# A four-layer recurrent kernel: bias written into the banks by ScalarE, states straight into the histories, GpSimd's work of a slot after its cell sum

### Which function is being tuned?

```python
# layer 0, each step t
a = x[t] @ Wx + b + h @ Wh
i, f, o, g = sigmoid(a[:, :D]), sigmoid(a[:, D:2*D]), sigmoid(a[:, 2*D:3*D]), tanh(a[:, 3*D:])
c = f * c + i * g
h = o * tanh(c)
# layer 3, each step t, z = output of layer 2
gate = sigmoid(h3 @ Wh.T + z[t] @ Wz.T + b)
h3 = tanh(h3 * (1 - alpha) + gate * z[t])
# each layer: x = x + layer(x)   (layer 2: x + base products + low rank products, on top of x)
```

### Which lines change?

ScalarE copies the bias from SBUF into each bank once VectorE has turned it (p_fig) or once its sigmoid is made (p_og), and TensorE waits for that where it made bias products. TensorE's side products move ahead of the input products. ScalarE's tanh of the cell goes to SBUF; VectorE writes h of layer 0 straight into its history in SBUF, ScalarE the tanh of layer 3, which is its state, into the other; z is read where it lies; the copies of h and z go, and their PSUM bank takes `og` instead. GpSimd's stop after `b_sum` goes: all its work of a slot stands behind `cp_new`, apart from the first two windows of a chunk. The histories are now ordered by step, then by tile.

```diff
-        stage = sb("stage", 2 * PIECE)
-        z3 = stage[:, 0:2 * S * W1]
-        hist3 = stage[:, 2 * S * W1:4 * S * W1]
+
+        RINGC = 2 * S * W1
+        HIST0, HIST3, Z3, WIN0 = W1, W1 + RINGC, W1 + 2 * RINGC, W1 + 3 * RINGC
+        WIN = KT * (HALO + C)
+        stage = sb("stage", WIN0 + 2 * WIN)
+        tanhc = stage[:, 0:W1]
+        hist0, hist3, z3 = (stage[:, a:a + RINGC] for a in (HIST0, HIST3, Z3))
+        win = stage[:, WIN0:WIN0 + 2 * WIN]
...
-        p_hx, p_cpg = pb("p_tanhc_h_h3_z"), pb("p_c_pre_g")
-        hx, cpg = p_hx[:, 0:4 * W1], p_cpg[:, 0:3 * W1]
+        p_ol, p_cpg = pb("p_o_one_leak_gate"), pb("p_c_pre_g")
+        og, cpg = p_ol[:, 0:4 * W1], p_cpg[:, 0:3 * W1]
...
+        def slot_at(first, q, t):
+            return first + (q * S + t) * W1
+
+        def pair(a, b):
+
+            return stage[:, a:2 * b - a].rearrange("p (x w) -> p x w", x=2)[:, :, 0:W1]
+
+        def parts_at(a, b, lo, hi):
+
+            if hi - lo == 2:
+                return pair(a, b)
+            at = b if lo else a
+            return stage[:, at:at + W1].rearrange("p (x w) -> p x w", x=1)
...
                     if slot:
-                        pool.wait_ge(b_sum, n + 1)
+                        pool.wait_ge(cp_new, n + 1)
                     if s in (0, 1) and has_mid(c):
                         window(c, p, 2 + s)
-                    conv_adds(c, adds[:1])
-
-                    if slot:
-                        pool.wait_ge(cp_new, n + 1)
-                    conv_adds(c, adds[1:])
+                    conv_adds(c, adds)
...
+            def preset(bank, lo, hi, done):
+                at = SMALL["bias"].start
+                nc.scalar.activation(bank[:, lo % NA:lo % NA + hi - lo], sp[:, at + lo:at + hi], ACT.Copy).then_inc(done, 1)
+
+            act.wait_ge(banks_open, 1)
+            preset(p_a, 0, NA, a_bias)
+            preset(p_b, NA, NA + NB, b_bias)
...
+                cn, _, sn = after(c, p, s)
+                next_l0, next_l3 = has_l0(cn), has_l3(cn, sn)
                 if l0:
+                    if next_l0:
+                        act.wait_ge(a_turn, n + 1)
+                        preset(p_a, 0, NA, a_bias)
                     act.wait_ge(a_sum, n + 1)
                     nc.scalar.activation(fi[:, :], gsa[:, 0:2 * W1], ACT.Sigmoid).then_inc(fi_sig, 1)
                     nc.scalar.activation(cpg[:, 2 * W1:3 * W1], gsa[:, 2 * W1:3 * W1], ACT.Tanh).then_inc(g_tanh, 1)
                 if l0 or l3:
                     act.wait_ge(b_sum, n + 1)
-                    og_v, hx_v = parts_of(og, 4), parts_of(hx, 4)
+                    og_v = parts_of(og, 4)
                     x = slice(0 if l0 else 3, 4 if l3 else 1, 3)
                     src = gsb[:, 0 if l0 else W1:2 * W1 if l3 else W1].rearrange("p (x w) -> p x w", w=W1)
                     nc.scalar.activation(og_v[:, x], src, ACT.Sigmoid).then_inc(og_sig, 1)
-                if has_l3(*after(c, p, s)[::2]):
-                    cn, pn, sn = after(c, p, s)
-                    if l3:
-                        act.wait_ge(hlgz_done, g3 + 1)
-                    q, t = l3_at(pn, sn)
-                    if t == 0:
-                        act.wait_ge(x3_done, KT * (cn - 2))
-                    zat = (q * S + t) * W1
-                    nc.scalar.activation(hx[:, 3 * W1:4 * W1], z3[:, zat:zat + W1], ACT.Copy).then_inc(z_taken, 1)
-                if l0 or l3:
+                    if next_l0 or next_l3:
+                        preset(p_b, NA, NA + NB, b_bias)
+                    q, t = l3_at(p, s)
+                    if l3 and t == 0 and not (isinstance(c, int) and c < 5):
+                        act.wait_ge(out_stored, 16 * (c - 4))
                     act.wait_ge(cp_new, n + 1)
-                    x = slice(0 if l0 else 2, 3 if l3 else 1, 2)
                     src = cpg[:, 0 if l0 else W1:2 * W1 if l3 else W1].rearrange("p (x w) -> p x w", w=W1)
-                    nc.scalar.activation(hx_v[:, x], src, ACT.Tanh).then_inc(cp_tanh, 1)
-                if l0 or l3:
-                    act.wait_ge(h_split, 2 * n + 4)
-                if l0:
-                    nc.scalar.activation(step_cols(hist0, p, s), kb(hx, W1), ACT.Copy).then_inc(h_kept, 1)
-                if l3:
-                    q, t = l3_at(p, s)
-                    if t == 0 and not (isinstance(c, int) and c < 5):
-                        act.wait_ge(out_stored, 16 * (c - 4))
-                    nc.scalar.activation(step_cols(hist3, q, t), kb(hx, 2 * W1), ACT.Copy).then_inc(h3_kept, 1)
+                    nc.scalar.activation(parts_at(0, slot_at(HIST3, q, t), 0 if l0 else 1, 2 if l3 else 1), src,
+                                         ACT.Tanh).then_inc(cp_tanh, 1)
...
-                    if not first:
-                        pe.wait_ge(a_turn, n + 1)
-                    for j in range(KT):
-                        mm(rows(p_a, j, 0, NA), sel_s[:, j * J:(j + 1) * J], bias_s[:, 0:NA], start=True, stop=False,
-                           skip_group_check=True)
+                    pe.wait_ge(a_bias, 1 if first else n + 2)
                     for a in (1, 0):
                         for k in range(KT):
                             for j in range(KT):
                                 mm(rows(p_a, j, 0, NA), x_stat(pn, k, sn), gates(wx, a, k, j, 0, NA), start=False,
                                    stop=False, skip_group_check=True)
                 if l0 or l3:
-                    if not first:
-                        pe.wait_ge(b_turn, n + 1)
-                    for j in range(KT):
-                        mm(rows(p_b, j, 0, NB), sel_s[:, j * J:(j + 1) * J], bias_s[:, NA:NA + NB], start=True,
-                           stop=False, skip_group_check=True)
+                    pe.wait_ge(b_bias, 1 if first else n + 2)
...
+            mm(p_a[:, 0:NA], wh[0][:, 0:P], wh[0][:, 0:NA], start=True, stop=True)
+            mm(p_b[:, 0:NB], wh[0][:, 0:P], wh[0][:, 0:NB], start=True, stop=True).then_inc(banks_open, 1)
             input_products(0, 0, 0, True)
 
             def body(c, p):
                 for s in range(S):
                     state_products(c, s)
+                    side_products(c, s)
                     input_products(c, p, s, False)
-                    if s in L2_AT:
...
-                og_v, hx_v, mm_v = parts_of(og, 4), parts_of(hx, 4), parts_of(mm_, 4)
+                og_v, mm_v = parts_of(og, 4), parts_of(mm_, 4)
                 lo, hi = (0 if l0 else 1), (2 if l3 else 1)
+                q, t = l3_at(p, s)
+                h0_at, h3_at, z_at = slot_at(HIST0, p, s), slot_at(HIST3, q, t), slot_at(Z3, q, t)
+                h3_old = slot_at(HIST3, q if t else 1 - q, (t - 1) % S)
                 if l0:
                     dve.wait_ge(a_mm, n + 1)
                     nc.vector.transpose(tza[:, :], p_a[:, 0:NA]).then_inc(a_turn, 1)
                     tt(mm_v[:, 0:3:2], parts_of(fi, 2), parts_of(cpg, 3)[:, 0:3:2], ALU.mult).then_inc(fcig_done, 1)
                 if l3:
                     dve.wait_ge(og_sig, n + 1)
-                    dve.wait_ge(z_taken, g3 + 1)
-                    tt(mm_v[:, 1:4:2], og_v[:, 2:4], hx_v[:, 2:4], ALU.mult).then_inc(hlgz_done, 1)
+                    if t == 0:
+                        dve.wait_ge(x3_done, KT * (c - 2))
+                    tt(mm_v[:, 1:4:2], og_v[:, 2:4], pair(h3_old, z_at), ALU.mult).then_inc(hlgz_done, 1)
                     dve.wait_ge(hlgz_done, g3 + 1)
                 if l0:
                     dve.wait_ge(fcig_done, n + 1)
                 if l0 or l3:
                     dve.wait_ge(og_sig, n + 1)
                     dve.wait_ge(cp_tanh, n + 1)
-                    x = slice(2 * lo, 2 * hi - 1, 2)
                     tt(h_v[:, lo * KT:hi * KT, 1, :].rearrange("p (x k) b -> p x k b", k=KT),
                        og_v[:, lo:hi].rearrange("p x (k b) -> p x k b", b=B),
-                       hx_v[:, x].rearrange("p x (k b) -> p x k b", b=B), ALU.mult).then_inc(h_split, 1)
+                       parts_at(0, h3_at, lo, hi).rearrange("p x (k b) -> p x k b", b=B), ALU.mult).then_inc(h_split, 1)
                     if l0:
-                        tt(hx[:, W1:2 * W1], og[:, 0:W1], hx[:, 0:W1], ALU.mult).then_inc(h_f32, 1)
+                        tt(stage[:, h0_at:h0_at + W1], og[:, 0:W1], tanhc, ALU.mult).then_inc(h_f32, 1)
                         dve.wait_ge(h_f32, n + 1)
                     dve.wait_ge(h_split, 2 * n + 3)
-                    tt(h_v[:, lo * KT:hi * KT, 2, :], kb(hx, (1 + lo) * W1, (hi - lo) * W1), h_v[:, lo * KT:hi * KT, 1, :],
+                    tt(h_v[:, lo * KT:hi * KT, 2, :].rearrange("p (x k) b -> p x k b", k=KT),
+                       parts_at(h0_at, h3_at, lo, hi).rearrange("p x (k b) -> p x k b", b=B),
+                       h_v[:, lo * KT:hi * KT, 1, :].rearrange("p (x k) b -> p x k b", k=KT),
                        ALU.subtract).then_inc(h_split, 1)
```

(85 more changed lines are left out.)

### Where does the old version spend its time?

How to read it: one execution, slowest core, us unless ns; L and a number is a source line. 1 busy time by engine, 2 the same in 40 slices (tenths; PEclk the granted TensorE clock), 3 DMA queues, 4 the chain that set the end, 5 groups by cost and what they waited for, 6 DMA issues and landing times.

```text
span 3338.5 us, 236836 instructions
## 1 busy us (share of the span) xinstructions
PE 3008.4 (90%) x106624; PEld 2290.3 (69%) x106624; DVE 2425.9 (73%) x7154; ACT 1621.6 (49%) x5248; POOL 1253.1 (38%) x1542
## 2 busy tenths in 40 slices
PE   1598999999999999999999999999999999999875
PEld 1466677777777777777777777777777777777654
DVE  5668777777777777777777777777777777777764
ACT  4434455455554544554455445555454555445542
POOL 0024434444343334434333444344344434433430
PEclk9999999999999999999999999999999999999875
DMA  7300000000000000000000000000000000000000
GB/s 266 141 17 17 17 17 24 24 24 18 24 17 18 24 24 24 18 24 17 24 18 24 24 24 18 23 18 17 25 24 24 24 18 24 17 18 24 16 16 15
DMA packets 17540, 99.35 MB, mean 30 GB/s; under 512 B 1840, under 2 KB 1840, under 8 KB 14528
## 3 DMA queue, kind: packets, MB, share of 16 engines
q1 hardware_dynamic: 16448, 83.58, 6.6%
HBM read 66.80 MB, written 16.78 MB: 25 GB/s over the span
## 4 chain that ended last, share of the span: by engine, by line
PE 62%; DVE 22%; issue 7%; ACT 6%; DMA 2%; DVEq 1%; POOL 0%; POOLq 0%; SPq 0%; ACTq 0%
PE p_fig L655 13%; PE p_fig L690 9%; PE p_fig L695 8%; PE p_m L724 6%; PE p_og L710 5%; PE p_og L667 5%; PE p_og L676 5%; PE p_proj L599 4%; PE p_og L701 4%; DVE gates_turned L1007 4%; PE p_fig L650 2%; DVE o_gate_turned L1013 2%; DVE p_c_pre_g L1029 2%; DVE states_split L1036 2%; DVE fc_hl_ig_gz L1024 2%
## 5 line engine op out<-in xcount | busy, mean ns | idle before, releaser
L354 POOL TENSOR_TENSOR conv<-conv,conv_products 128x256 f32<-128x256 f32 x960 | 704.0, 747 | 1238.5 <-DVE o_gate_sums L1016 1143.8
L1007 DVE STREAM_TRANSPOSE gates_turned<-p_fig 128x384 f32<-128x384 f32 x512 | 296.7, 580 | 346.1 <-PE p_fig L695 309.8
L690 PE MATMUL p_fig<-wh_lo,states_split 128*32 128x384 bf16 x8192 | 429.2, 329 | 70.2 <-DVE states_split L1036 65.4
L503 ACT ACTIVATE sig_f_i<-fig_sums 128x128 f32<-128x128 f32 x512 | 158.5, 310 | 603.3 <-DVE fig_sums L1010 599.6
L655 PE MATMUL p_fig<-wx_lo,x_split 128*32 128x384 bf16 x8192 | 424.6, 326 | 0.4 <-issue 0.3
L655 PE MATMUL p_fig<-wx_hi,x_split 128*32 128x384 bf16 x8192 | 424.8, 326 | 0.0
L695 PE MATMUL p_fig<-wh_hi,states_split 128*32 128x384 bf16 x8192 | 423.7, 327 | 0.0
L493 ACT ACTIVATE conv_products<-stage,small_params 128x256 f32<-128x256 f32 x960 | 422.8, 504 | 0.0
L895 DVE SCALAR_TENSOR_TENSOR p_conv<-stage,small_params,p_conv 128x256 f32<-128x256 f32 x896 | 403.3, 479 | 0.0
L528 ACT ACTIVATE h_history<-p_tanhc_h_h_z 128x64 f32<-128x64 f32 x512 | 114.8, 224 | 493.0 <-DVE states_split L1043 493.0
L690 PEld LDWEIGHTS p_fig<-wh_lo,states_split 128*32 128x32 bf16 x8192 | 172.3, 96 | 227.1 <-DVE states_split L1036 96.6
(11 more groups left out here) (169 smaller groups left out, 6956.1 us busy)
## 6 DMA issues: line engine op xcount, KB each, us to landing
stage<-pieces_dram SPq DMA_DIRECT2D x15, 2048.0 KB, 8.0
x_in<-xT_dram SPq DMA_DIRECT2D x34, 512.0 KB, 3.3
x_res<-xT_dram SPq DMA_DIRECT2D x32, 512.0 KB, 3.2
out_dram<-stage SPq DMA_DIRECT2D x32, 512.0 KB, 2.8
small_params<-small_dram SPq DMA_DIRECT2D x1, 685.5 KB, 3.4
conv_products<-cond_dram SPq DMA_DIRECT2D x1, 32.0 KB, 4.0
```

The lines of the kernel that those rows point to most:

```text
L354: nc.gpsimd.tensor_tensor(t, t, prod[:, (n % RING) * C:(n % RING + 1) * C], ALU.add).then_inc(conv_add, 1)
L690: mm(rows(p_a, j, 0, NA), hs[:, k * HS:k * HS + 2 * B], gates(wh, 1, k, j, 0, NA), start=False, stop=False, skip_group_check=True)
L1007: nc.vector.transpose(tza[:, :], p_a[:, 0:NA]).then_inc(a_turn, 1)
```

### How long did it take before?

| | |
|---|---|
| time, median of 3 | 3339.07 us (3337.82 to 3339.6) |
| profiled execution: time, span | 3340.61 us, 3338.5 us |
| PE (TensorE) busy | 3008.4 us, 90% |
| DVE (VectorE) busy | 2425.9 us, 73% |
| ACT (ScalarE) busy | 1621.6 us, 49% |
| POOL (GpSimd) busy | 1253.1 us, 38% |
| chain that ended last | PE 62%, DVE 22%, issue 7%, ACT 6%, DMA 2% |
| idle of PE before the first state products (L690), in all | 70.2 us |
| a difference of 64x256 float32 with two SBUF operands, GpSimd idle (L911, at 1633.45 us) | 0.41 us |
| slots with a step of either layer (count of L1013) | 566, of which 512 have layer 0 |

### Faster or slower?

Run time went down by 1.6%.

The changed kernel takes 3286.61 us (3284.06 to 3290.05, four runs) against 3339.34 us for the kernel before: 0.9842 of it, 95% interval 0.9825 to 0.9859. That is 53 us less, and 3275 us was forecast.

The account below looks back on a forecast made before the run. TensorE's stream of products was taken to bound most slots, with the recurrence behind it. Per chunk 3.3 + 1.2 - 2.6 = 1.9 us, over 32 chunks 61 us faster: 3275 us, range 3195 to 3365.

Parts of the forecast that it names:

- 2.6 us given back: GpSimd's hold-ups of the low half and gate sums: 0.3 us in five slots, 0.1 in eleven, per chunk.
- Bias products: TensorE's stream without them: each of 11 slots in 16 with side products loses 0.3 us, 3.3 us a chunk.
- The slots without side products: Slots where the bias copy and the recurrence were to end about together; no gain counted there.
- Earlier side products and a freed ScalarE: Fewer VectorE waits; ScalarE without state wait and three small copies, helping the logarithm's slot: 1.2 us a chunk on both.
- The low half of the state waits for GpSimd: With two SBUF operands, up to 0.7 us, some 0.4 mean, where two or more GpSimd operations follow the cell sum.
- The reading that it rested on: Product after the scan, two SBUF operands: 0.88 us amid adds; a difference of that size alone: 0.41.
- GpSimd, one add later, holds up gate sums: VectorE's gate sums delayed by some 0.3 us in half of the slots; TensorE hides most where it bounds.
- The sum: 3.3 + 1.2 - 2.6 = 1.9 us a chunk, over 32 chunks 61 us faster.
- The other outcome: Low half, then gate sums wait full GpSimd operations; recurrence bounds all slots: 0.4 us more in 10, 3400 us; slower 0.17.

### Why was the prediction right?

The main cause is that the bias products left TensorE's stream. With the bias copied by ScalarE and the side products first, and nothing else changed, the kernel took 0.976 of its time, 78 us less; with the side products first alone it took 0.998, in another job. The rest of the change is worth little in sum: with the states in SBUF added it took 0.972, with GpSimd behind the cell sum as well, which is the whole change, 0.979. These three ran on one chip; on the chip of the result the whole change took 0.984.

A slot is one step of the recurrence, a chunk 16 slots, and a time of a slot is a median over 24 chunks. The low half is the last operation of VectorE on a new state; the gate sum is its first sum after a transpose. The forecast added up, for a chunk: 3.3 us and 1.2 us gained, 2.6 us given back, 1.9 us in all.

- **Bias products: 0.3 us in each of the 11 slots with side products, 3.3 us.** Right in kind, somewhat high. Where TensorE bounds a slot it fell from 5.97 to 5.70 us, 0.27 us. With bias and order alone the 11 slots together fell by 2.9 us. The slots without side products were to gain nothing; three of them took 6.23, 5.41 and 5.13 us against 6.19, 5.41 and 5.13, but the slot of the logarithm rose by 0.4 us, from 6.53 to 6.96, since a bias copy stands there in front of the late sigmoid. That left 2.4 us. In the whole change TensorE waits in such slots for the bias copy (128 us in all) where it waited for the new state.
- **Earlier side products and a freed ScalarE: 1.2 us a chunk.** Right in kind, somewhat low. The order alone brought 8 us by the measured times, 0.24 us a chunk, and nothing by the median slots. The slot of the logarithm fell by 1.27 us, from 6.53 to 5.26 us, and by 1.70 from the 6.96 of bias and order alone. What did it came with the states in SBUF: without ScalarE's copies of them and its wait for the new state the slot took 5.63 us. In the whole change it is 5.26, where the slot ahead of it is 0.3 us longer.
- **The low half of the state waits for GpSimd, 0.4 us in the mean.** The mechanism was right, the size too small. The low half took 0.82 us in the middle of the run, where it had taken 0.29, a wait of 0.5 us; 0.84 us where an add holds it up, 1.27 us where GpSimd's operations of 1.16 us do. With adds of 16 columns instead of 256 it took 0.29 us again in five slots. The reading that it rested on was off: the product of 0.88 us amid adds was compared with a difference that takes 0.41, but the product alone takes 0.60 us, as the kernel before with the short adds shows, so 0.28 us of it was wait. TensorE hid most of the low half's wait in the slots that it bounds, as forecast: slots 13 and 14 are at 5.70 us, though in slot 14 the low half takes 0.84 us.
- **GpSimd, one add later, holds up gate sums by 0.3 us in half of the slots.** This step failed. The sum of the turned gates has a median of 0.36 us, as before, in 14 of 16 slots, and of 0.48 in slot 10. Only in slot 0 is it really met, by GpSimd's windows, in nearly every second chunk (the fence below this list): 0.95 us, and the slot takes 6.24 us. In the chunks between it is at 0.36 us, but ScalarE's sigmoid starts 1.3 to 1.9 us after the transpose instead of 1.05; why was not followed up. The later start costs all the same, 22 us on one chip, in other places: it shifts GpSimd's long operations onto the low half, which takes 0.57 us in the mean with the first add put back and 0.82 without. Slot 7 takes 5.79 us, and 5.28 with the first add put back; slot 10 5.93 and 5.27; slot 0 6.22 and 5.70.
- **The sum.** Against the kernel with bias and order alone, the slots other than that of the logarithm are longer by 2.7 us in sum, where 2.6 us a chunk was counted as given back. So the failed term and the one that was too small offset each other: the low half cost in fact what the gate sums were to cost. The gains were 2.4 and 1.7 us instead of 3.3 and 1.2. In median slots that leaves 1.4 us a chunk, 46 us (1.0 to 1.5 us, depending on the chunks taken). The means differ by 2.0 us; some 0.4 us of that is that TensorE waited less without a visible cause (23 us between 600 and 3000 us before, 14 after), for which the forecast had no term. That 61 us came so near to the measured 53 is luck in part.
- **The other outcome,** in which the recurrence bounds nearly every slot by full waits at the low half and at the gate sums, came in its first half: the low half takes 0.77 us or more in 12 of 16 slots. It did not cost the time, since TensorE's stream hides it in the slots that it bounds and the sums are met in one slot alone. With GpSimd moved behind the new state the sums are met (0.62 us in the mean) and the kernel takes 0.9965 of before.

Slot 0 in the timeline of the changed kernel, VectorE and then GpSimd; the sum is issued at 1670.23 us, just as the second of two windows follows on the first (0.73 us each), and ends after that one:

```profile
1669.61 0.58 DVE L996 STREAM_TRANSPOSE gates_turned<-p_fig 128x384 f32<-128x384 f32 x1 [1.26 <-PE p_fig L690]
1670.23 0.96 DVE L999 TENSOR_TENSOR fig_sums<-gates_turned 128x192 f32<-128x192 f32 x1
...
1669.54 1.43 POOL L376 TENSOR_TENSOR stage<-x_res,stage 128x256 f32<-128x256 f32 x2
```

### What carries over to other kernels?

When one engine's stream bounds a slot, what is taken out of it counts nearly in full; a table of slot times, before against after, shows which slots they are and is less blurred by irregular waits than the time is. Before an operand is moved from PSUM to SBUF, look at what GpSimd runs at that moment: here an operation of VectorE with two SBUF operands waited until the GpSimd operation under way had ended (0.84 us instead of 0.29 at the start of an add, 1.27 at the start of an operation of 1.16 us), so the length of those operations and their place relative to the chain matter more than their total. Parts of a change that look like one idea should be timed alone: here one part brought 78 us and another cost 22.

### What did the runs show of the hardware?

The kernel before took 3339 us on one chip and 3386, 3392 and 3409 us in three other jobs. The changed kernel was profiled on two: 3287 us on the first chip, 3315 us in a later job. Its slot medians are the same in both, 93.69 and 93.79 us a chunk in sum; the means are 93.95 and 94.88 us. What differs is the time in which TensorE waits for nothing that the profile shows: from 600 to 3000 us 14 us in the first, 37 us in the second. In the kernel before it was 23 us, and with GpSimd's adds cut to 16 columns, on another chip, 93 us. The largest such waits of the kernel before, and then of the one with the short adds, in that stretch (us in total, times, longest):

```profile
PE p_og L676 <- issue: 11.4, 25, 1.9
```

```profile
PE p_og L676 <- issue: 44.3, 69, 1.7
PE p_og L710 <- issue: 14.3, 22, 0.9
PE p_og L667 <- issue: 12.7, 25, 1.1
```

The changed kernel's ratio was 0.984 on the first chip and 0.9785 in the later job. TensorE's program is written out for all 36 chunks and has 4% fewer instructions after the change, so a late supply of instructions would fit; that these waits are for instructions was not shown. The number of TensorE's instructions alone does not set them: three kernels with the same 102314 matmuls had 59 us (bias and order alone), 43 us (states in SBUF too) and 37 us (the whole change) on one chip.

GpSimd waits for VectorE as well: four adds took 3.23 us in slot 5 of the changed kernel, amid the low half, the scan and the product after it, where four of them alone would take 2.9 us at the 0.72 us of one.
